# Order of the attention step: both output halves of tile t-1 ahead of the context of tile t

**Profiler page.** The page is one execution under the profiler, slowest core; times in us unless marked ns, Lnnn a source line. Parts: engine busy times, 40 slices in busy tenths (PEclk is TensorE's granted clock), DMA queues, the critical chain, the costliest instruction groups (busy, mean ns, idle before and its releaser), DMA issues. The chain is left out here.

```text
span 2996.1 us, 41492 instructions
## 1 busy us (share of the span) xinstructions
PE 2802.2 (94%) x15870; PEld 2196.8 (73%) x15870; DVE 1671.1 (56%) x2374; ACT 811.4 (27%) x1114; POOL 424.4 (14%) x452
## 2 busy tenths in 40 slices
PE   7999999999996999998289999999988999999995
PEld 6777776666664778886268888888866888888884
DVE  6887776777776566666434443444444344444434
ACT  3333334344343222221131212122232222212121
POOL 0222221111111222222220000000024000000003
PEclk9999999999997999999589999999998999999997
DMA  6566633445465766772141111111125111111112
GB/s 216 191 233 205 201 125 124 159 156 165 156 177 157 189 169 170 179 181 73 62 163 49 49 42 56 42 51 47 49 90 198 55 43 49 49 49 49 43 41 78
DMA packets 226985, 342.98 MB, mean 114 GB/s; under 512 B 52065, under 2 KB 118113, under 8 KB 226849
## 3 DMA queue, kind: packets, MB, share of 16 engines
q1 hardware_dynamic: 212128, 298.12, 33.3%
q0 software_dynamic: 9536, 33.58, 3.1%
q10 hardware_dynamic: 5184, 9.44, 1.0%
HBM read 248.34 MB, written 92.72 MB: 114 GB/s over the span
## 5 line engine op out<-in xcount | busy, mean ns | idle before, releaser
L1443 DVE TENSOR_TENSOR f_acc<-f_o_ps,f_acc 128x512 f32<-128x512 f32 x512 | 346.3, 688 | 243.7 <-PE f_o_ps L1665 243.7
L1647 PE MATMUL f_h_ps<-f_xt_hi,f_w_hi 128*128 128x512 f32 x1024 | 403.2, 394 | 13.7 <-DVE f_xt_lo L1450 13.7
L1665 PE MATMUL f_o_ps<-f_w_hi,f_h_hi 128*128 128x512 f32 x1024 | 401.6, 392 | 15.1 <-DVE f_acc L1443 15.1
L1647 PE MATMUL f_h_ps<-f_xt_lo,f_w_hi 128*128 128x512 f32 x1024 | 401.3, 392 | 0.0
L1647 PE MATMUL f_h_ps<-f_xt_hi,f_w_lo 128*128 128x512 f32 x1024 | 400.9, 392 | 0.0
L1665 PE MATMUL f_o_ps<-f_w_lo,f_h_hi 128*128 128x512 f32 x1024 | 400.7, 391 | 0.0
L1665 PE MATMUL f_o_ps<-f_w_hi,f_h_lo 128*128 128x512 f32 x1024 | 400.4, 391 | 0.0
L1537 ACT ACTIVATE f_w_hi<-f_raw 128x1024 fp32r<-128x1024 f32 x128 | 135.1, 1055 | 921.5 <-DMA f_raw<-in_w 921.4
L598 DVE SCALAR_TENSOR_TENSOR p_stacked<-p_mm,p_bias,p_cs 64x512 f32<-64x512 f32 x384 | 287.9, 750 | 137.5 <-ACT p_squares L752 84.9
L1431 DVE TENSOR_TENSOR f_w_lo<-f_raw,f_w_hi 128x1024 fp32r<-128x1024 f32 x128 | 156.3, 1221 | 340.3 <-ACT f_w_hi L1537 340.3
L509 POOL TENSOR_TENSOR p_stage<-p_stage,p_spread 128x512 f32<-128x512 f32 x128 | 168.8, 1324 | 525.2 <-DMA p_spread<-norm_scratch 511.3
(11 more groups left out here) (180 smaller groups left out, 4331.0 us busy)
## 6 DMA issues: line engine op xcount, KB each, us to landing
f_raw<-in_w SPq DMA_DIRECT2D x128, 512.0 KB, 3.6
p_spread<-norm_scratch SPq DMA_DIRECT2D x256, 128.0 KB, 3.9
feat_scratch<-p_stage SPq DMA_DIRECT2D x128, 256.0 KB, 2.9
p_xt<-in_x SPq DMA_DIRECT2D x32, 512.0 KB, 4.1
m_kraw<-feat_scratch SPq DMA_DIRECT2D x32, 512.0 KB, 7.8
m_qf<-feat_scratch SPq DMA_DIRECT2D x8, 2048.0 KB
m_xr<-in_x SPq DMA_DIRECT2D x32, 512.0 KB, 7.2
out_x<-m_xr SPq DMA_DIRECT2D x32, 512.0 KB, 4.6
```

The lines of the kernel that those rows point to most:

```text
L1443: nc.vector.tensor_tensor(acc[at], o_ps[j % O_BANKS][:], acc[at], ALU.add).then_inc(added, 1)
L1647: last = nc.tensor.matmul(h_ps[b][f][:], a, w, start=(k == 0 and t == 0), stop=(k == KT - 1 and t == 2))
L1665: last = nc.tensor.matmul(o_ps[j % O_BANKS][:], a, b, start=(f == 0 and t == 0), stop=(f == FT - 1 and t == 2))
```

**Timings so far.**

| | before |
|---|---|
| time, median of 3 runs | 2995.66 us (2990.07 to 3000.16) |
| profiled execution | 2997.84 us, span 2996.1 us |
| busy share of the span | PE 94%, DVE 56%, ACT 27%, POOL 14% |
| mean granted TensorE clock | 0.964 of full speed |
| attention steps | about 985 to 1400 us of the span |

**Computes.**

```python
qp = _softmax_kernel(q, rand_matrix)      # sine and cosine features, 64 per head
kp = _softmax_kernel(k, rand_matrix)
kv = jnp.einsum('bhsf,bhsd->bsfd', kp, v)       # summed over heads, at each token by itself
out = jnp.einsum('bhsf,bsfd->bhsd', qp, kv)
out = out.reshape(b, s, HID)
return out @ Wo.T + bo
```

**Change tried.** TensorE runs both output halves of tile t-1 in one piece, and the context of tile t after them. VectorE's list is put in the matching order: the remainder of the context of tile t now comes after route of tile t-2 and the bias of the second half of tile t-1. No instruction is added or left out.

```diff
@@ VectorE @@
                 if 0 < t <= tiles:
                     add_bias(t - 1, 0)
-                if t < tiles:
-                    for c in range(SUBS):
-                        context_low(t, c)
                 if t >= 2:
                     route(t - 2)
                 if 0 < t <= tiles:
                     add_bias(t - 1, 1)
+                if t < tiles:
+                    for c in range(SUBS):
+                        context_low(t, c)
@@ TensorE @@
                 if t:
-                    output(t - 1, 0)
+                    for h in range(HALVES):
+                        output(t - 1, h)
                 if t < tiles:
                     context_of(t)
-                if t:
-                    output(t - 1, 1)
```

**Outcome.** Change in run time: +0.87%.

With the change the kernel takes 3020.11 us (median of 4 runs, 3017.39 to 3025.57), against 2994.07 us before on the same chip: a ratio of 1.0087, interval 1.0063 to 1.0112. Timed once more on a later occasion, beside other kernels, it took 3024.72 us against 2990.07 us, a ratio of 1.0113 (1.0096 to 1.0131). The change makes the kernel about 1% slower. The profiled execution took 3017.39 us, with a span of 3015.6 us and a mean granted clock of 0.967.

A forecast was written before the change was run, and what follows sets the result against it. TensorE was taken to bound the attention stage; a step of some 14.45 us against 13.6 us gave 30 x 0.85 = 25 us, plus about 2 us in the last tile: 3022 us expected, range 3010 to 3038 us.

The forecast's parts named there:

- The main cause: Attention steps: only the scores stay before the first output product, 2.2 us against 3.15 us, so TensorE idles about 1 us.
- What bounds the stage: Attention stage: TensorE is busy for all 54.40 us of a window, so whatever leaves it waiting adds to the time.
- The size of a step: Attention step: 3.15 us to remainder, 0.1 hand-over, 5.70 and 5.6 output halves; some 14.45 us against 13.6 us.
- The rival: Small products joined: removing two shape switches of some 0.4 us per step, about 2996 us; within 0.3% 0.07, faster 0.03.
- The last tile: End of the attention stage: its output has no scores before it, so it waits about 2 us.
- route still finds its slack during the output products: VectorE's list in the attention steps: route still fits during the output products; no time was added for it.

**Why the prediction was right.**

The prediction gave 3022 us with 3010 to 3038 us; measured were 3020.11 us. The main cause is the one it named: TensorE now waits 1.11 us in each steady step for the remainder of the context, and the step has grown from 13.60 to 14.40 us.

- **What bounds the stage, right.** It said that whatever leaves TensorE waiting is added to the time. TensorE filled the stretch wholly before; after, it stands idle for 1.11 us in a step, and the step has grown.
- **The main cause, right.** It said that between the context and the first product that reads it only the scores are left, which take less time than the split of the context. The trace names that wait 30 times, and experiments bear it out: with the same order of blocks, but with the 16 products of each half that need only the rounded part run first, the wait fell to 0.27 us and the step from 14.40 to 13.58 us, while the two halves took the same 11.2 us; the kernel took 2993.54 us, 1.0017 times the kernel before. The other half of the change, taken alone, moved the time in the same manner: with TensorE's order put back and VectorE's list kept, the remainder came later still, the wait was 1.7 to 1.8 us, and the kernel took 3092.89 us, of which some 43 us are not the wait but a lower clock behind it.
- **The size of a step, right but for a slip.** It added up the way from context to remainder, a hand-over and two output halves to 14.45 us. Its terms make 14.55 us; measured were 14.40 us, of which 3.15 us lead to the remainder, 0.05 us are the hand-over and 11.20 us the two halves. With the right sum the forecast would have been some 3 us higher, by the same 30 steps. Over 23 steady steps the growth is 331.4 - 312.8 = 18.6 us.
- **The rival, there but small.** Small blocks side by side and halves in one piece were said to save as much as the wait costs if each switch of product shape cost 0.4 us. The step grew by 0.80 us with 1.11 us of idling in it, so the new order saved 0.3 us a step elsewhere; with the wait cut to 0.27 us and the step at 13.57 us the saving comes out the same.
- **The last tile, mis-sized.** The prediction took 2 us for it. The wait was 2.04 us, but then TensorE's clock fell to its lower level, 1.2 GHz: for about 3 us the products ran 0.43 us apart instead of 0.23 us, and the granted clock was 0.57 over the 4 us in which this lies. From the last context to the routing the cost was 3.6 us.
- **The step that failed: that route still finds its slack during the output products.** In the steady steps it does. In an early step, while GpSimd still had features of the projection stage to scale, the residual came late, route waited for it, and the remainder stood behind route in VectorE's new list: 21.2 us for that step. With VectorE's list put back and TensorE's new order kept, that step took 14.4 us and the kernel 3013.29 us instead of 3024.72 us on one chip. So some 11 us of the loss in that comparison belong to the list, which the prediction had at nothing. In the kernel that runs the products of the rounded part first, putting the list back changed nothing that can be told from scatter (1.0015 times the kernel before, against 1.0017), so it is not shown that the list costs as much once the wait is nearly closed. The forecast total held by luck, because two errors met: it counted 0.85 us for each early step as well, but with the list put back the eight early steps took 125.7 to 127.7 us, against 128.8 us before, compared at equal work. The kernel before had stalls of its own there, of up to 5.69 us, for scores that VectorE had not masked yet; that such waits take the place of the uncovered one is argued, not shown.

So the loss is 18.6 us of uncovered wait in the steady steps, 7 to 9 us in the eight early ones, where that wait and the list's order mix, and 3.6 us at the end. What is open is why the kernels with the wait nearly closed still measure some 5 us above the kernel before.

**What to carry to other kernels.**

When blocks are reordered on the bounding engine, take each result that goes to another engine and comes back, and sum the work that stays between leaving and return; a block that looks like one of several equals may be the cover of a round trip. Where the order has to be kept, look for the part of the consumer that can start on what is ready first: here 16 of 24 products needed only the rounded part, and running them first won nearly all of it back. And in an engine's list that runs in order, keep an instruction that the bounding engine waits for ahead of one that may itself wait for a slow chain.

**What the runs showed of the hardware that was not expected.**

TensorE's granted clock can fall behind idle times of about 2 us. With 1.11 us of idling in each step of 14.40 us it stayed at 1.00. With TensorE's order put back and VectorE's changed list kept, nearly every step had a wait of 1.81 us and took 17.07 us: the granted clock was 0.90 over such a step, about a microsecond into the products it fell, and they ran 0.43 us apart instead of 0.23 us for about 3 us. A single wait of 2.04 us in the last tile of the changed kernel made it fall too. The length of the wait alone does not decide it. In the kernel with TensorE's order put back two steps in a row took 15.5 us at a granted clock of 1.00, the first with a wait of 1.69 us, the second with the same 1.81 us as the slow ones; what differed is not shown. So a wait left uncovered can cost more than its length: in the kernel with TensorE's order put back, 1.6 us in each of the 17.07 us steps came from the clock.

The ratio of the two distances is close to two, as between 1.2 and 2.4 GHz. The Trainium skill, page "TensorE: Matmul & The Clock Gate", section "Part 1: The HAM clock gate", describes these two levels and says that TensorE's own recent activity decides between them; the distances of 0.43 and 0.23 us agree with the levels.
